# B and C rows of a state-space scan: spread by matmuls, or sent to all partitions by transfers from DRAM

### Which function is being tuned?

```python
x = x + attention0(layernorm(x))                 # 16 heads of 8, causal softmax
x = x + ffn0(layernorm(x))                       # attention, then 8 experts, top 2
# Mamba block
u = silu(causal_conv4(u) + conv_b)               # 256 channels
dbc = einsum('bld,rd->blr', u, W_x)              # dt_in (8), B (16 states), C (16 states)
dt = softplus(dt_in @ W_dt.T + dt_bias)
dA = exp(dt[..., None] * A)                      # per channel and state
dBu = dt[..., None] * B[:, :, None, :] * u[..., None]
h = dA * h + dBu                                 # scan over the tokens
y = einsum('bdn,bn->bd', h, C)                   # sum over the 16 states
x = x + ((y + u * D) * silu(z)) @ W_out.T
x = x + ffn1(layernorm(x))                       # 16 experts, top 4
```

### What does the change do?

The projection's 40 rows (B, C, dt_in) are copied to SBUF in one ScalarE operation (in place of four copies and two subtractions that split them into three bf16 parts); B's and C's 32 rows go to a DRAM scratch; and for each group one transfer brings B's two rows to all 128 partitions (4 KB to each, 512 KB), another C's. SyncE issues them among its other transfers, in one fixed order. The 32 spreading matmuls and the 32 row copies of a turn are gone. Two maxima of sequence 0 come ahead of the convolution, and two of sequence 1 (with their turn) behind chunk 1 on VectorE and behind six steps of attention on TensorE.

```diff
 # SyncE
+            def dbc_rows(it):
+                made, copied = counted(bb.released(it, "dbc"), dbc_out.at(it, 16))
+                sp.wait_ge(*made)
+                sp.dma_start(bc_dram[:, :], dtin[0:2 * NS, :]).then_inc(dbc_out.sem, 16)
+                sp.wait_ge(*copied)
+            def rows(it, g):
+                b = g % 2
+                if g >= 2:
+                    free_b, free_c = counted(dbr.filled(it, (g - 2, ND - 1)), hsr.filled(it, (g - 2, ND - 1)))
+                    sp.wait_ge(*free_b)
+                else:
+                    free_c, = counted((base_ready.at(it, 1), out_stored.at(it, 0))[g])
+                sp.dma_start(brow[:, b, :, :],
+                             bc_dram[2 * g:2 * g + 2, :].unsqueeze(0).to_broadcast([P, 2, T]))\
+                  .then_inc(b_in[b].sem, 16)
+                sp.wait_ge(*free_c)
+                sp.dma_start(crow[b], bc_dram[NS + 2 * g:NS + 2 * g + 2, :].unsqueeze(0).to_broadcast([P, 2, T]))\
+                  .then_inc(c_in[b].sem, 16)
...
+            def together(a, b, load_next):
+                front, back = steps_of(a, b)
+                front(stack, 0, 0)
+                front(stack, 0, 1)
+                back(dbc_rows)
+                back(rows, 0)
+                front(maxima, 0, 0)
+                back(rows, 1)
+                back(rows, 2)
+                front(maxima, 0, 1)
+                if load_next:
+                    front(next_x)
+                for g in (3, 4, 5):
+                    back(rows, g)
+                front(stack, 1, 0)
+                back(rows, 6)
+                front(stack, 1, 1)
+                back(rows, 7)
+                for n in range(NSEQ):
+                    front(maxima, 1, n)
+                back(store)
...
 # TensorE
                 back(nb_turn, "ynT", norm_b, 0)
+                front(max_pass, 0, 0, 0)
                 back(project_in, "u", 0)
+                front(max_pass, 0, 0, 1)
                 back(project_in, "z", DIN)
-                for g in range(4):
+                for g in (2, 3):
                     front(max_pass, 0, 0, g)
                 back(project_x)
...
                 back(start_y)
-                for g in (2, 3):
-                    front(max_pass, 0, 1, g)
-                back(spread_row, 0, 0)
-                back(spread_row, 0, 1)
+                front(max_pass, 0, 1, 2)
+                front(max_pass, 0, 1, 3)
+                for g in range(6):
+                    front(attend, 0, 0, g)
                 for g in (4, 5):
                     front(max_pass, 0, 1, g)
                 front(max_turn, 0, 1)
-                back(spread_row, 0, 2)
-                back(spread_row, 0, 3)
-                for g in range(6):
-                    front(attend, 0, 0, g)
-                    if 1 <= g <= 2:
-                        back(spread_row, 1, g - 1)
...
 # VectorE
                 back(apply_twice, 0, dve_b, x2, xl, nb, mv_b, rstd_b, rstd_s_b, norm_b)
+                for g in (0, 1):
+                    front(maximum, 0, 0, g)
                 back(convolve)
-                for g in range(4):
+                for g in (2, 3, 4):
                     front(maximum, 0, 0, g)
-                back(split_bc)
-                for g in (4, 5):
-                    front(maximum, 0, 0, g)
+                front(maximum, 0, 0, 5)
                 back(softplus_x)
                 for g in (0, 1):
                     front(maximum, 0, 1, g)
                 back(softplus_w)
                 front(second_part, 0, 0)
+                for g in (2, 3):
+                    front(maximum, 0, 1, g)
                 back(softplus)
-                for g in (2, 3, 4, 5):
-                    front(maximum, 0, 1, g)
                 back(dt_u)
                 back(dt_b_u, 0)
-                front(second_part, 0, 1)
                 for c in range(len(chunks)):
                     if c + 1 < len(chunks):
                         back(dt_b_u, c + 1)
                     back(scan, c)
                     back(times_c, c)
+                    if c == 1:
+                        for g in (4, 5):
+                            front(maximum, 0, 1, g)
+                        front(second_part, 0, 1)
...
 # ScalarE
-            def split_bc(it):
+            def dbc_copy(it):
                 act.wait_ge(*bb.filled(it, "dbc"))
...
+                A(dtin[:, :], bb.buf("dbc")[0:2 * NS + NDT, :], ACT.Copy).then_inc(bb.sem_free("dbc"), 1)
...
                 back(softplus_exp)
                 front(first_part, 0, 0)
                 back(softplus_ln)
-                back(row_copy, 0, 0)
-                back(row_copy, 0, 1)
                 back(decays, 0, 0)
+                front(exponent, 0, 0, 0)
+                back(decays, 0, 1)
+                front(exponent, 0, 0, 1)
+                for g in range(2, 6):
+                    front(exponent, 0, 0, g)
                 front(first_part, 0, 1)
...
```

More of the change, by code:

```diff
@@ L146 @@
 ]
-STEPS_DVE_A, STEPS_DVE_B, STEPS_ACT = 18, 42, 1
+STEPS_DVE_A, STEPS_DVE_B = 18, 42
 PARTS_AT = {0: ((0, 1), (3, 4), (2,)), 1: ((1,), (2,), (0, 3))}
@@ L153 @@
 STACK_DMAS = sum(len(at) for at in STACK_AT.values())
-W_READY = 17
+W_READY = 16
 SCORES_AT = [[6, 7], [8, 9], [10, 11], [12, 13], [14, 15]] + [[]] * (2 * NCH - 5)
@@ L162 @@
 OUT1_AT = 13
-ROWS_FIRST = [(0, k) for k in range(4)] + [(1, 0), (1, 1)]
-ROWS_AT = [[(g + 1 + d, k) for k in ((0, 1) if d else (2, 3)) if g + 1 + d < NCH] for g in range(NCH) for d in range(ND)]
 def normalised(steps):
@@ L178, in attention_uses @@
     vt = [[("vT", a, s, half) for half in range(2)] for s in range(NSEQ)]
-    return (up + smax[0] + smax[1][:2] + [("mT", a, 0)] + smax[1][2:] + [("mT", a, 1)]
-            + probs[0][:6] + [vt[0][0]] + probs[0][6:] + probs[1][:2] + [vt[0][1]] + probs[1][2:6]
+    mt = [("mT", a, s) for s in range(NSEQ)]
+    if a == 0:
+        first = smax[0] + smax[1][:2] + mt[:1] + smax[1][2:4] + probs[0][:6] + [vt[0][0]] + smax[1][4:] + mt[1:]
+    else:
+        first = smax[0] + smax[1][:2] + mt[:1] + smax[1][2:] + mt[1:] + probs[0][:6] + [vt[0][0]]
+    return (up + first + probs[0][6:] + probs[1][:2] + [vt[0][1]] + probs[1][2:6]
             + [vt[1][0]] + probs[1][6:] + [vt[1][1]])
@@ L222, in build_program @@
         expert0, expert1 = sb("expert0", [P, E0 * K0]), sb("expert1", [P, E1 * K1])
-        pick = sb("pick", [NPART * 2 * NS, 2 * NS], BF16)
         minus_half = sb("minus_half", [P, 2, NT])
@@ L252, in build_program @@
         dtin = sb("dtin", [2 * NS + NDT, T])
-        bcp = sb("bcp", [NPART * 2 * NS, T], BF16)
         brow = sb("brow", [P, 2, 2, T])
-        bcr, bc2 = dtin[0:2 * NS, :], brow[0:2 * NS, 1, 1, 0:T // 2].bitcast(BF16)
         diag = sb("diag", [P, ND, P])
@@ L286, in build_program @@
         part_dram = nc.dram_tensor("part_scratch", (2, 5, HD, H, T), BF16, kind="Internal").ap()
+        bc_dram = nc.dram_tensor("bc_scratch", (2 * NS, T), F32, kind="Internal").ap()
         max_dram = nc.dram_tensor("max_scratch", (2, H, T), BF16, kind="Internal").ap()
@@ L305, in build_program @@
         bb = ring("bb", [ps_bb[:, :]],
-                  ["xfT", "router0"] + [("down0", e) for e in range(E0)] + ["ynT", "dbc"] + [("row", g, k) for g, k in ROWS_FIRST + [row for rows in ROWS_AT for row in rows]]
+                  ["xfT", "router0"] + [("down0", e) for e in range(E0)] + ["ynT", "dbc"]
                   + ["out", "yhT", "router1", "gT", "bias"] + [("down1", e) for e in range(E1)])
@@ L341, in build_program @@
         conv_ready, u_ready = signal("conv_ready", 1), signal("u_ready", 1)
-        b1_ready, b2_ready, b2c_ready, b3_ready = (signal(n, 1) for n in ("b1_ready", "b2_ready", "b2c_ready", "b3_ready"))
+        dbc_out = signal("dbc_out", 16)
+        b_in = [signal(f"b_in{b}", NCH // 2 * 16) for b in range(2)]
+        c_in = [signal(f"c_in{b}", NCH // 2 * 16) for b in range(2)]
         spa_ready, spe_ready, spw_ready, spl_ready = (signal(n, ND if n == "spa_ready" else 1) for n in
@@ L354, in build_program @@
         dve_b = Steps(sem("dve_b"), STEPS_DVE_B)
-        act_steps = Steps(sem("act_steps"), STEPS_ACT)
         raw_w1, raw_gu = da, (dbu, hst)
@@ L363, in build_program @@
              inp["gate_up"][E1 // 2:E1].rearrange("e h n -> h e n")),
-            (tmp[:, 0:P], inp["mask_qk"]), (tmp[:, P:2 * P], inp["mask_kq"]), (ident[:, :], inp["ident"]), (tmp[0:NPART * 2 * NS, 2 * P:2 * P + 2 * NS], inp["pick"]),
+            (tmp[:, 0:P], inp["mask_qk"]), (tmp[:, P:2 * P], inp["mask_kq"]), (ident[:, :], inp["ident"]),
             (decay[:, :, :], inp["A_log"].rearrange("(d p) n -> p d n", p=P)),
@@ L404, in counted @@
                 return marks
[L406 to L446, removed]
@@ L448, in back, with stack @@
-            def back(it):
+            def stack(it, a, wave):
+                of_parts, units = WAVES[wave]
+                split = counted(*((p1_ready, p2_ready, p3_ready)[i].at(it, 2 * a + w + 1)
```

(121 more changed lines are left out.)

### What does the profiler show before the change?

One profiled execution on the slowest core, in us unless ns is written; L12 is line 12 of the kernel. 1 busy time (PEld: TensorE's weight loads), 2 busy tenths in 40 slices (PEclk: granted clock), 3 DMA queues, 4 the chain that ended last, 5 costly groups with the idle time before them and its releaser, 6 DMA issues.

```text
span 5031.0 us, 67750 instructions
## 1 busy us (share of the span) xinstructions
PE 3834.2 (76%) x23040; PEld 2502.7 (50%) x23040; DVE 3439.6 (68%) x5985; ACT 2091.8 (42%) x3715; POOL 599.1 (12%) x452
## 2 busy tenths in 40 slices
PE   3587778787787887778777787877778877787866
PEld 2354546455463554536455463554536545464534
DVE  2267686776868667686676867667686676867767
ACT  0243444533345343354433445343453533445343
POOL 0001102011020100202011020110202011020101
PEclk7788888887888888888888888878888888888888
DMA  4111110112121021220112211021210212211100
GB/s 90 29 32 29 31 31 17 23 25 34 29 32 29 4 34 29 32 31 7 29 30 32 31 28 23 14 34 29 32 31 4 32 29 32 31 19 21 23 2 3
DMA packets 82081, 135.90 MB, mean 27 GB/s; under 512 B 14202, under 2 KB 75794, under 8 KB 76946
## 3 DMA queue, kind: packets, MB, share of 16 engines
q1 hardware_dynamic: 81684, 130.87, 16.3%
HBM read 87.83 MB, written 42.99 MB: 26 GB/s over the span
## 4 chain that ended last, share of the span: by engine, by line
PE 52%; DVE 20%; issue 18%; ACT 6%; POOL 2%; DMA 1%; SPq 1%; DVEq 0%; POOLq 0%; ACTq 0%
PE ps_bc L705 8%; PE ps_am L570 5%; PE ps_bb L751 5%; DVE sb_hst L1141 5%; PE ps_sc L520 3%; DVE sb_mx L973 2%; PE ps_bc L727 2%; PE ps_sc L518 2%; PE ps_bc L729 2%; PE ps_bc L728 2%; PE ps_sc L545 2%; PE ps_am L572 2%; PE ps_bb L681 2%; DVE sb_dbu L1167 2%; DVE sb_hst L1150 2%
## 5 line engine op out<-in xcount | busy, mean ns | idle before, releaser
L705 PE MATMUL ps_bc<-sb_hst,sb_ident 128*128 128x512 f32 x1024 | 608.6, 725 | 243.7 <-DVE sb_hst L1150 243.7
L1141 DVE TENSOR_TENSOR_SCAN sb_hst<-sb_da,sb_dbu 128x1024 f32<-128x1024 f32 x256 | 598.3, 2337 | 5.0 <-ACT sb_da L1508 2.9
L973 DVE TENSOR_REDUCE sb_mx<-ps_sc 128x4 f32<-128x1024 f32 (+1 forms) x384 | 459.3, 1220 | 194.3 <-PE ps_sc L520 191.7
L518 PE MATMUL ps_sc<-sb_mask_qk,sb_identb 128*128 128x128 bf16 x2048 | 408.4, 260 | 195.9 <-DVE sb_mx L973 109.9
L1410 ACT ACTIVATE sb_tmp<-ps_sc 128x768 f32<-128x768 f32 x512 | 411.6, 811 | 310.7 <-PE ps_sc L551 305.5
L1657 POOL TENSOR_TENSOR sb_nb_acc<-sb_nb_acc,sb_brow 128x512 f32<-128x512 f32 x256 | 335.2, 1309 | 1241.2 <-ACT sb_brow L1542 1241.2
L705 PEld LDWEIGHTS ps_bc<-sb_hst,sb_ident 128*128 128x128 f32 x1024 | 208.9, 220 | 482.9 <-DVE sb_hst L1150 323.6
L520 PE MATMUL ps_sc<-sb_ks,sb_qs 72*128 72x256 bf16 (+1 forms) x2048 | 422.6, 296 | 0.0
L751 PE MATMUL ps_bb<-sb_down,sb_hst 128*128 128x128 f32 x2048 | 306.0, 295 | 119.0 <-DVE sb_hst L1233 106.3
L1508 ACT ACTIVATE sb_da<-sb_dt,sb_decay 128x510 f32<-128x510 f32 x512 | 338.8, 712 | 113.3 <-DVE sb_hst L1141 113.1
L518 PEld LDWEIGHTS ps_sc<-sb_mask_qk,sb_identb 128*128 128x128 bf16 x2048 | 242.9, 120 | 274.6 <-DVE sb_mx L973 146.0
(11 more groups left out here) (220 smaller groups left out, 7546.1 us busy)
## 6 DMA issues: line engine op xcount, KB each, us to landing
part_scratch<-sb_parts SPq DMA_DIRECT2D x288, 128.0 KB, 2.4
sb_qs<-part_scratch SPq DMA_DIRECT2D x128, 256.0 KB
sb_ks<-part_scratch SPq DMA_DIRECT2D x128, 256.0 KB
sb_xin<-in_x SPq DMA_DIRECT2D x16, 256.0 KB, 3.0
sb_qs<-part_scratch SPq DMA_DIRECT2D x32, 128.0 KB
sb_ks<-part_scratch SPq DMA_DIRECT2D x32, 128.0 KB
out_y<-sb_nb_acc SPq DMA_DIRECT2D x16, 256.0 KB, 2.4
sb_da<-in_w SPq DMA_DIRECT2D x1, 1024.0 KB
```

The costliest lines, as they stand in the source:

```text
L518: mm(dst[:, (j + 1) * n - P:(j + 1) * n], identb[:, :], mask_qk[:, :], start=True, stop=False, skip_group_check=True)
L705: last = mm(bc.buf("y")[:, d * T:(d + 1) * T], ident[:, :], hsr.buf(use)[:, j * T:(j + 1) * T], start=False, stop=(g == NCH - 1 and j == 1))
L973: V.tensor_reduce(mx[:, 2 * s + qt, h0:h0 + 2 * T // n], sc.buf(use).rearrange("p (h k) -> p h k", k=n), AX.X, ALU.max, negate=True).then_ ...
L1141: V.tensor_tensor_scan(hsr.buf(use), dar.buf(use), dbr.buf(use), 0.0, ALU.mult, ALU.add)\
```

### How fast was the old version?

| what | before |
|---|---|
| time, median of 3 (range) | 5033.48 us (5032.8 to 5035.5) |
| profiled execution, time / span | 5032.79 us / 5031.0 us |
| mean granted TensorE clock | 0.833 of full speed |
| TensorE busy | 3834.2 us, 76% |
| VectorE busy | 3439.6 us, 68% |
| ScalarE busy | 2091.8 us, 42% |
| GpSimd busy | 599.1 us, 12% |
| DMA queue for data, share of 16 engines | 16.3%, 130.87 MB |

### What was expected?

VectorE, back to back in the scan's tail, would wait for B's rows in the one transfer queue: with 1 us elsewhere, +16 us in each of 15 turns, 240 us, slightly less taken: 5250 us, range 5030 to 5370.

### Did it help?

The edit cost 4.6% of the run time.

The changed kernel takes 5264.84 us (median of 4 runs, 5255.48 to 5270.38) against 5034.42 us, a ratio of 1.0456 (95% interval 1.0438 to 1.0474). The profiled execution spans 5253.7 us; 15 turns run both halves, so the 230 us are 15.4 us a turn.

The account below looks back on a forecast made before the run.

Parts of the forecast that it names:

- +16 us a turn: Whole loop turn: late B rows in the tail plus 1 us elsewhere, in each of 15 full turns, 240 us.
- the middle of the turn: Prelude and first chunks of the scan: some 4 us gained, then given back with 1 us more.
- the tail: Scan's last groups, 6 and 7, where VectorE runs back to back: B's rows land late, 5 and 10 to 14 us.
- 5 us too late: Group 6's B, queued behind four stack loads: 1.5 MB from 2526.77 land at about 2539.5, 5 us late.
- 10 to 14 us more: Group 7's B, behind the second stack loads (1.28 MB): lands about 2558 to 2562 against 2548 wanted.
- best rate: Faster transfer rate assumed for group 7's B: landing at about 2558, against 2562 at 0.12 MB per us.
- some 4 us: Wait of 6.67 us after chunk 0's scan starts: early maxima and no row copies gain some 4 us.
- I give the 4 us back, and 1 us more: Sequence 1's last two maxima behind chunk 1's scan: their turn, store, load and attention queue up, costing 4 plus 1 us.
- The way to the other side: Row transfers land in time, prelude waits stay won: 8 us a turn, ending at 4915 us; faster given 0.15.

### Why was the prediction right?

The prediction was 5250 us in 5030 to 5370, slower, by +16 us a turn or a little less (1 in the middle of the turn, 5 and the lower end of 10 to 14 in the tail); it came to 5264.84 us, and the starts of VectorE's steps in the two timelines, mean of 13 turns, give +15.0 us a turn (303.79 to 318.81).

**The main cause: the B rows of groups 6 and 7, the last two of the scan's eight, come late.** They stand in the one queue behind the stack transfers (the stores and loads by which the queries and keys of the second attention are stacked through DRAM), and keep VectorE waiting 238.4 us in all (4.3 us for the copied rows before): 5.2 us a turn for group 6 and 10.7 us for group 7. That is 15.9 us, against the 15.0 us by which the turn grew; the other terms nearly cancel. A row transfer of 512 KB takes 4.0 us (median of 128, page of the changed kernel); in the turn shown the one for group 6 took 10.4 us, behind four loads, and the one for group 7 15.1 us, behind six. Group 7's was also issued late: SyncE first waits for three stores, which took 10.26 us to land, from 2640.07 to 2650.35. With all four row transfers of these groups put ahead of all stack loads, same bytes, the kernel took 5097.9 us: no wait for a row was left, and 167 of the 230 us were back.

The prediction had forecast this step and its path: "5 us too late" for group 6, behind the four loads, and "10 to 14 us more" for group 7, behind the six. Group 6's came nearly to the microsecond. In group 7's sum two errors cancelled. The prediction let the second loads start 20 us after the first (2547 against 2526.77); they started 14.5 us after (2650.35 against 2635.89). From there it gave B 11 to 15 us to land, at a "best rate" for which it names no row and at 0.12 MB per us; it took 17.7 us (VectorE starts at 2668.00). The step could be read from the kernel before, since three stores of 128 KB behind four loads of 256 KB already took till 2538.57 to land there, at 0.12 MB per us.

The Trainium skill, page "DMA: Bandwidth & Descriptors", section "Two DMAs through the same engine are not ordered", says that within one queue of one transfer engine descriptors start in order but are pipelined. The trace is in line with the order of the starts: 15.1 us behind six loads against 4.0 us as a median, and 5.7 us when group 7's B was issued just ahead of those loads. How far transfers overlap no run here shows by itself.

**Place or volume.** Mostly the place in the queue; that volume costs anything is not shown. With only the two B transfers put ahead, the kernel took 5220.14 us: group 7's C stayed behind the loads, and VectorE waited 88.1 us for it in all. With B and C ahead, the waits for rows ended, but TensorE waited 3.40 us in the turn shown for the last stack loads before the second attention's maxima. Of 15.9 us a turn, 11.0 came back. Yet in that kernel the transfer engines stood idle for 4 us just ahead of the loads (DMA share 0.00 from 2572.5 to 2576.5), while SyncE, in its fixed order, waited for the buffer of group 7's C. That part of the rest is order of issue too.

**The middle was wrong in its sizes.** The prediction expected "some 4 us" of gain in the prelude (the steps ahead of the first scan) and the first chunks, out of a wait of 6.67 us for the first normalising turn, and "I give the 4 us back, and 1 us more" for the maxima moved behind chunk 1. That wait fell only to 5.21 us, and by the scan of chunk 10 the change has lost 4.7 us a turn, not 1.

- The two maxima moved ahead of the convolution show no gain: the convolution starts 2.78 us later, and from there to the first scan it is 2.84 us less, though the two maxima moved behind chunk 1 left that stretch as well. With those two put back it is 3.0 us more and 2.0 us less; the early two alone were not put back. The scores for the first of them stand ahead of the projection of u on TensorE and wait for the first attention's stack loads, as TensorE's timeline of the changed kernel shows:

```profile
2526.03 0.29 PE L558 MATMUL ps_sc<-sb_mask_qk,sb_identb 128*128 128x128 bf16 x1 [1.51 <-DMA sb_ks<-part_scratch]
...
2582.63 0.59 PE L571 MATMUL ps_sc<-sb_ident,sb_mx 128*16 128x128 f32 x2 [5.76 <-DVE sb_mx L991]
```

- The work taken off ScalarE and TensorE does gain: 1.05 us from scan 0 to scan 1, 3.48 us from scan 2 to scan 10, and with the moved maxima put back 1.09 and 4.70 us. Whether the row copies or the spreading matmuls are worth it was not tried apart.
- The moved maxima cost 9.29 us from scan 1 to scan 2 (14.01 against 4.72 us), where 5 were forecast. The second line above is the reason: TensorE stands still for 5.76 us, because VectorE makes these two maxima only after chunk 1, and TensorE, in its fixed order, goes on to the next steps of attention and to chunk 0's sum only behind their turn; chunk 2's scan, which writes the buffer that this sum reads, then waits 5.30 us. With these maxima put back alone, the kernel took 5129.19 us, 136 us less, and the waits for B stayed (236.9 us). So this is a second cause, nearly as large as the late rows (167 us).

**What the prediction didn't see** is a gain behind the scan: 1.28 us up to the gating of y (the product right behind the scan) and 4.17 us from there on. It made up for the 3.7 us by which the middle was too rosy. The late rows were foreseen; that the total came within 15 us was luck, by two errors of opposite sign.

**The way to the other side was real, its mechanism only in part.** It was put at 4915 us, 8 us a turn won from the waits of the prelude, if the row transfers land in time. With all rows of groups 6 and 7 ahead of the stack loads and the maxima in their old place, the kernel took 4946.42 us, a ratio of 0.9854 to the kernel before (95% interval 0.9799 to 0.991), 5.5 us a turn less. But the wait for the first normalising turn is still 5.8 us there (mean of 13 turns, 6.67 before); 4.6 us are won from scan 2 to scan 10 (52.93 to 48.30 us).

### What carries over to other kernels?

Before work is moved from an engine to the transfer queue, list what already stands in that queue when each new transfer is issued, and compare the landing with the moment at which the data are wanted; 4.0 us of transfer became 15.1 us behind 1.28 MB that nobody needed yet. In a queue with one fixed order, put those first that are wanted first, the last of a group included: with B ahead but C behind, much of the wait only changed its name. A wait of the issuing engine for one buffer holds back every transfer behind it, even while the transfer engines are idle. A step moved "into a wait" is a loss when another engine's fixed order stands behind it: two maxima of 1.2 us each, moved with their turn, cost 9.3 us from one scan to the next.

### What did the runs show that was not expected?

The kernel after is faster just behind the scan, though nothing was changed there. The windows of 5 and 4 us that hold the output projection, before and after (TensorE's granted clock is the number behind the last bracket):

```profile
2562.00:2567.00 5.00, 4.36 (x35) 4.01 (x35) 1.58 (x2) 0.00 (x0) 0.00 (x0) 0.78 0.01 3
```

```profile
2685.00:2689.00 4.00, 3.36 (x34) 3.03 (x34) 1.43 (x2) 0.00 (x0) 0.00 (x0) 1.00 0.00 0
```

and the projection's 16 matmuls, in TensorE's timeline before and after:

```profile
2561.32 3.39 PE L714 MATMUL ps_bb<-sb_wout,sb_y 128*128 128x128 f32 x16 [1.48 <-DVE sb_y L1176]
```

```profile
2684.81 2.05 PE L740 MATMUL ps_bb<-sb_wout,sb_y 128*128 128x128 f32 x16 [1.41 <-DVE sb_y L1186]
```

They took 2.05 us at full clock (2.4 GHz) against 3.39 us at a mean of 0.78, and it is the same in 14 of the 15 turns with both halves before and in all 15 after. In the experiments' kernels they took 2.05 us throughout as well. Ahead of them TensorE had run at 1.2 GHz in both kernels (0.50 from 2556 to 2562 before, 0.50 from 2667 to 2680 after), but after the change its last eight sums of the scan ran in one piece of 6.07 us, where before four of them came behind an idle time of 0.96 us. Such a piece is not needed for it. In the first full turn of the kernel before, and in three turns of the kernel with only the moved maxima put back, the last eight sums ran as two groups of four, 1.98 us each (3.78 us at 1.2 GHz), and the 16 matmuls behind them took 2.05 us too. What raised the clock sooner stays open.
